# Last stage of a decoder: float values with the rounding constant are transposed, the constant goes in the copy

### What is the reference?

```python
def _weight_quant(w):
    scale = 1.0 / jnp.clip(jnp.mean(jnp.abs(w)), 1e-05)
    wq = jnp.clip(jnp.round(w * scale), -1.0, 1.0) / scale
    return w + jax.lax.stop_gradient(wq - w)
def _act_quant(x):
    scale = 127.0 / jnp.clip(jnp.max(jnp.abs(x), axis=-1, keepdims=True), 1e-05)
    xq = jnp.clip(jnp.round(x * scale), -128.0, 127.0) / scale
    return x + jax.lax.stop_gradient(xq - x)
def _bitlinear(x, w):
    return jnp.einsum('bsi,oi->bso', _act_quant(x), _weight_quant(w))
gate = jax.nn.silu(_bitlinear(x, w_gate))     # 128 -> 512
up = _bitlinear(x, w_up)                      # 128 -> 512
return _bitlinear(gate * up, w_down)          # 512 -> 128
...
x = _layernorm(x + _L1_ffn_ref(x, ...), axis=-1)
```

### What does the change do?

The rounded values are no longer freed of the constant before the transpose. TensorE transposes the float32 values with the constant in them (against a float32 identity, where it transposed bf16 values before), and ScalarE's copy out of PSUM adds minus the constant and writes bf16. VectorE's `xq` and GpSimd's `hq` go away. GpSimd, and no longer ScalarE, scales the wide values and adds the constant (`hm`). The output product moves from the end of a step to the start of the next one, the last phase moves by a step, and there are 40 steps where there were 39.

```diff
--- before.py
+++ after.py
@@ -1613,7 +1613,7 @@
 
 def bit_ffn(nc, K, out):
 
-    LAG = 7
+    LAG = 8
     C = FB // 128
     G = 4
     with ExitStack() as ctx:
@@ -1633,7 +1633,6 @@
         inv = sb("inv", [S, 2, G])
         dg = sb("dg", [S, 2, 2, G])
         xm = sb("xm", [S, 2, D])
-        xq = sb("xq", [S, 2, D], BF16)
         xqT = sb("xqT", [D, 2, S], BF16)
         gate = sb("gate", [S, 2, FB])
         h = sb("h", [S, 4, FB])
@@ -1642,7 +1641,7 @@
         inv2 = sb("inv2", [S, 2, 2])
         dh = sb("dh", [S, 4, 2])
         hm = sb("hm", [S, 2, FB])
-        hq = sb("hq", [S, 2, FB], BF16)
+        down = sb("minus_magic", [128, 1])
         hqT = sb("hqT", [128, 2, FB], BF16)
         r = sb("r", [S, 2, D])
         bn = sb("bn", [S, 6])
@@ -1651,22 +1650,26 @@
         rstd = sb("rstd", [S, 2, 1])
         xo = sb("xo", [S, 2, D])
         Bk = K.bank
-        xT_b, g_b, u_b, hT_b, y_b, w_b = Bk[0][:].bitcast(BF16), Bk[1], Bk[2], Bk[3][:].bitcast(BF16), Bk[4], Bk[5]
+        xT_b, g_b, u_b, hT_b, y_b, w_b = Bk[0], Bk[1], Bk[2], Bk[3], Bk[4], Bk[5]
+        wT_b = Bk[3][:].bitcast(BF16)
 
         wr, wsum_s, wtot_p, wp, wT_p, wT_s = sem("wr"), sem("wsum"), sem("wtot"), sem("wp"), sem("wT_ps"), sem("wT")
         am_s, step_s, inv_s, dg_s = sem("am"), sem("step"), sem("inv"), sem("dg")
-        xm_s, xq_s, xT_p, xT_s, gu_p, g_s, h_s = (sem("xm"), sem("xq"), sem("xT_ps"), sem("xT"), sem("gu_ps"),
+        xm_s, xT_p, xT_s, gu_p, g_s, h_s = (sem("xm"), sem("xT_ps"), sem("xT"), sem("gu_ps"),
                                                   sem("gate"), sem("h"))
         am2_s, step2_s, inv2_s, dh_s = sem("am2"), sem("step2"), sem("inv2"), sem("dh")
-        hm_s, hq_s, hT_p, hT_s, y_p, r_s = sem("hm"), sem("hq"), sem("hT_ps"), sem("hT"), sem("y_ps"), sem("r")
+        hm_s, hT_p, hT_s, y_p, r_s, down_s = (sem("hm"), sem("hT_ps"), sem("hT"), sem("y_ps"), sem("r"),
+                                               sem("minus_magic"))
         stat, agg, veps_s, rst, x_s, out_s = (sem("stat"), sem("agg"), sem("veps"), sem("rst"), sem("x_new"),
                                               sem("stored"))
         block = ctx.enter_context(nc.Block())
 
         @block.gpsimd
         def _(pool):
-            def body(t, p):
-                i, b = t - 6, t % 2
+            nc.gpsimd.memset(down[:], -MAGIC).then_inc(down_s, 1)
+
+            def body(t, p):
+                i, b = t - 7, (t - 7) % 2
                 if live(i, NB):
                     wait(pool, agg, i + 1)
                     nc.gpsimd.tensor_tensor(veps[:, b], mv[:, b, 1:2], K.eps[:, 0:1], ALU.add).then_inc(veps_s, 1)
@@ -1674,11 +1677,11 @@
                     nc.gpsimd.tensor_tensor(rstd[:, b], veps[:, b], K.half[:, 0:1], ALU.pow).then_inc(rst, 1)
                 i, b = t - 4, t % 2
                 if live(i, NB):
-                    wait(pool, hm_s, i + 1)
+                    wait(pool, inv2_s, i // 2 + 1)
                     wait(pool, hT_p, i - 1)
-                    nc.gpsimd.tensor_tensor(hq[:, b], hm[:, b], K.magic[:].to_broadcast([S, FB]), ALU.subtract
-                                            ).then_inc(hq_s, 1)
-                i, b = t - 6, t % 2
+                    nc.gpsimd.tensor_scalar(hm[:, b], h[:, i % 4], inv2[:, i // 2 % 2, b:b + 1], MAGIC,
+                                            ALU.mult, ALU.add).then_inc(hm_s, 1)
+                i, b = t - 7, (t - 7) % 2
                 if live(i, NB):
                     wait(pool, rst, i + 1)
                     wait(pool, out_s, (i - 1) * 16)
@@ -1742,11 +1745,11 @@
                 nc.vector.tensor_scalar(wqb[:, n], wq[:, n], -1.0, None, ALU.max).then_inc(wr, 1)
             for n in range(3):
                 dve.wait_ge(wT_p, n + 1)
-                nc.vector.tensor_copy(wT[:, n], hT_b[:, 0:FB]).then_inc(wT_s, 1)
+                nc.vector.tensor_copy(wT[:, n], wT_b[:, 0:FB]).then_inc(wT_s, 1)
 
             def body(t, p):
                 k = t // G + 1
-                i6, b6 = t - 6, t % 2
+                i6, b6 = t - 7, (t - 7) % 2
                 if live(i6, NB):
                     wait(dve, y_p, i6 + 1)
                     wait(dve, x_s, i6 - 1)
@@ -1776,10 +1779,6 @@
                     wait(dve, step2_s, pair + 1)
                     wait(dve, hm_s, (pair - 1) * 2)
                     nc.vector.reciprocal(inv2[:, pb], step2[:, pb]).then_inc(inv2_s, 1)
-                if live(t, NB):
-                    wait(dve, xm_s, t + 1)
-                    wait(dve, xT_p, t - 1)
-                    nc.vector.tensor_scalar(xq[:, t % 2], xm[:, t % 2], -MAGIC, None, ALU.add).then_inc(xq_s, 1)
                 if chain:
                     wait(dve, r_s, (pair - 3) * 2)
                     nc.vector.tensor_scalar(dh[:, pair % 4], step2[:, pb], wmean[:, 2:3], None, ALU.mult).then_inc(dh_s, 1)
@@ -1800,10 +1799,12 @@
 
         @block.scalar
         def _(act):
+            act.wait_ge(down_s, 1)
+
             def body(t, p):
                 if live(t, NB):
                     wait(act, inv_s, t // G + 1)
-                    wait(act, xq_s, t - 1)
+                    wait(act, xT_p, t - 1)
                     nc.scalar.activation(xm[:, t % 2], K.X[:, t, :], ACT.Identity, bias=K.magic[:],
                                          scale=inv[:, t // G % 2, t % G:t % G + 1]).then_inc(xm_s, 1)
                 i, b = t - 2, t % 2
@@ -1817,18 +1818,12 @@
                 if live(i, NB):
                     wait(act, xT_p, i + 1)
                     wait(act, gu_p, (i - 1) * 2)
-                    nc.scalar.copy(xqT[:, b], xT_b[:, 0:S]).then_inc(xT_s, 1)
+                    nc.scalar.activation(xqT[:, b], xT_b[:, 0:S], ACT.Identity, bias=down[:]).then_inc(xT_s, 1)
                 i, b = t - 5, (t - 5) % 2
                 if live(i, NB):
                     wait(act, hT_p, i + 1)
                     wait(act, y_p, i - 1)
-                    nc.scalar.copy(hqT[:, b], hT_b[:, 0:FB]).then_inc(hT_s, 1)
-                i, b = t - 4, t % 2
-                if live(i, NB):
-                    wait(act, inv2_s, i // 2 + 1)
-                    wait(act, hq_s, i - 1)
-                    nc.scalar.activation(hm[:, b], h[:, i % 4], ACT.Identity, bias=K.magic[:],
-                                         scale=inv2[:, i // 2 % 2, b:b + 1]).then_inc(hm_s, 1)
+                    nc.scalar.activation(hqT[:, b], hT_b[:], ACT.Identity, bias=down[:]).then_inc(hT_s, 1)
             steps(NB, LAG, body)
 
         @block.tensor
@@ -1839,12 +1834,20 @@
                 pe.wait_ge(wr, n + 1)
                 wait(pe, wT_s, n)
                 for c in range(C):
-                    last = nc.tensor.transpose(hT_b[:, 128 * c:128 * c + 128], wqb[:, n, 128 * c:128 * c + 128],
+                    last = nc.tensor.transpose(wT_b[:, 128 * c:128 * c + 128], wqb[:, n, 128 * c:128 * c + 128],
                                                K.identb[:])
                 last.then_inc(wT_p, 1)
             pe.wait_ge(wT_s, 3)
 
             def body(t, p):
+                i, b = t - 6, t % 2
+                if live(i, NB):
+                    wait(pe, hT_s, i + 1)
+                    wait(pe, r_s, i)
+                    for c in range(C):
+                        last = nc.tensor.matmul(y_b[:, 0:D], hqT[:, b, 128 * c:128 * c + 128],
+                                                wT[:, 2, 128 * c:128 * c + 128], start=(c == 0), stop=(c == C - 1))
+                    last.then_inc(y_p, 1)
                 i, b = t - 2, t % 2
                 if live(i, NB):
                     wait(pe, xT_s, i + 1)
@@ -1854,25 +1857,17 @@
                     nc.tensor.matmul(u_b[:], xqT[:, b], wT[:, 1], start=True, stop=True).then_inc(gu_p, 1)
                 i, b = t - 1, (t - 1) % 2
                 if live(i, NB):
-                    wait(pe, xq_s, i + 1)
+                    wait(pe, xm_s, i + 1)
                     wait(pe, xT_s, i)
-                    nc.tensor.transpose(xT_b[:, 0:S], xq[:, b], K.identb[:]).then_inc(xT_p, 1)
+                    nc.tensor.transpose(xT_b[:, 0:S], xm[:, b], K.ident[:]).then_inc(xT_p, 1)
                 i, b = t - 5, (t - 5) % 2
                 if live(i, NB):
-                    wait(pe, hq_s, i + 1)
+                    wait(pe, hm_s, i + 1)
                     wait(pe, hT_s, i)
                     for c in range(C):
-                        last = nc.tensor.transpose(hT_b[:, 128 * c:128 * c + 128], hq[:, b, 128 * c:128 * c + 128],
-                                                   K.identb[:])
+                        last = nc.tensor.transpose(hT_b[:, 128 * c:128 * c + 128], hm[:, b, 128 * c:128 * c + 128],
+                                                   K.ident[:])
                     last.then_inc(hT_p, 1)
-                i, b = t - 5, (t - 5) % 2
-                if live(i, NB):
-                    wait(pe, hT_s, i + 1)
-                    wait(pe, r_s, i)
-                    for c in range(C):
```

(3 more changed lines are left out.)

### What does the profiler show before the change?

The page is one execution under the profiler, slowest core; times in us unless marked ns, Lnnn a source line. Parts: engine busy times, 40 slices in busy tenths (PEclk is TensorE's granted clock), DMA queues, the critical chain, the costliest instruction groups (busy, mean ns, idle before and its releaser), DMA issues. The chain is left out here.

```text
span 1743.1 us, 36395 instructions
## 1 busy us (share of the span) xinstructions
PE 1512.0 (87%) x12020; PEld 1145.7 (66%) x12020; DVE 1348.1 (77%) x3290; ACT 1199.2 (69%) x3064; POOL 1077.4 (62%) x1410
## 2 busy tenths in 40 slices
PE   5999997689999858847999999999999999998565
PEld 3666665467777747725777777777777777776232
DVE  3777774768878658757888889889889888985685
ACT  3777774445555467537888778878888877875585
POOL 2445454247776647568677777767767777760387
PEclk9999999889999979968999999999999999999555
DMA  7200000053333100000000000000000000000000
GB/s 194 68 2 2 2 2 2 1 94 98 102 89 98 57 1 1 1 1 1 2 2 2 1 2 2 2 2 1 2 2 2 2 2 2 2 2 1 5 22 23
DMA packets 39545, 38.94 MB, mean 22 GB/s; under 512 B 7065, under 2 KB 27521, under 8 KB 39233
## 3 DMA queue, kind: packets, MB, share of 16 engines
q1 hardware_dynamic: 39360, 36.63, 8.1%
HBM read 34.39 MB, written 2.23 MB: 21 GB/s over the span
## 5 line engine op out<-in xcount | busy, mean ns | idle before, releaser
L1286 POOL TENSOR_TENSOR e_rs<-e_ssm,minus_half 128x8 f32<-128x8 f32 x192 | 330.1, 1719 | 16.0
L1460 ACT ACTIVATE e_prob<-psum,e_neg_max 128x256 f32<-128x256 f32 x512 | 236.0, 473 | 148.3 <-DVE e_neg_max L1348 111.0
L1502 PE MATMUL psum<-e_w_part,e_nT_part 128*128 128x512 f32 x960 | 293.1, 425 | 15.1 <-ACT e_v L1490 11.1
L812 POOL TENSOR_TENSOR c_hid_part<-wg,c_hid_part 128x512 fp32r<-128x512 f32 x112 | 166.2, 1502 | 93.3 <-ACT c_hid_part L871 93.3
L1348 DVE TENSOR_REDUCE e_neg_max<-psum 128x2 f32<-128x512 f32 x256 | 163.7, 681 | 68.0 <-PE psum L1547 66.2
L1502 PEld LDWEIGHTS psum<-e_w_part,e_nT_part 128*128 128x128 f32 x960 | 164.8, 193 | 46.5 <-ACT e_v L1490 18.0
L1284 POOL TENSOR_SCALAR e_ssm<-e_ss 128x8 f32<-128x8 f32 x192 | 70.2, 366 | 186.2 <-DVE e_ss L1368 186.2
L1564 PE MATMUL psum<-ident,e_prob 128*128 128x128 f32 x1024 | 161.8, 281 | 9.8 <-DVE e_probT L1354 7.7
L367 ACT ACTIVATE a_prob<-psum,a_neg_max 128x128 f32<-128x128 f32 x512 | 139.7, 390 | 19.1 <-DVE a_neg_max L303 19.1
L1362 DVE TENSOR_SCALAR e_prob<-e_prob,e_rden 128x256 f32<-128x256 f32 x512 | 146.1, 349 | 4.5
L1564 PEld LDWEIGHTS psum<-ident,e_prob 128*128 128x128 f32 x1024 | 112.5, 141 | 44.1 <-issue 40.2
(11 more groups left out here) (265 smaller groups left out, 3721.0 us busy)
## 6 DMA issues: line engine op xcount, KB each, us to landing
c_wide<-comb_rows SPq DMA_DIRECT2D x32, 256.0 KB, 3.4
c_wide<-comb_rows SPq DMA_DIRECT2D x16, 224.0 KB, 3.0
c_wide<-comb_rows SPq DMA_DIRECT2D x16, 192.0 KB, 3.2
c_wide<-comb_rows SPq DMA_DIRECT2D x16, 160.0 KB, 3.0
ctx_tok<-in_ctx SPq DMA_DIRECT2D x4, 512.0 KB, 7.0
c_wide<-comb_rows SPq DMA_DIRECT2D x16, 128.0 KB, 3.2
out_dram<-f_xo SPq DMA_DIRECT2D x32, 64.0 KB, 1.6
x_tok<-in_x SPq DMA_DIRECT2D x4, 448.0 KB, 6.8
```

The costliest lines, as they stand in the source:

```text
L812: nc.gpsimd.tensor_tensor(hidp[1][:, n % PARTS], hid[:, n % RING], hidp[0][:, n % PARTS].bitcast(F32), ALU.subtract).then_inc(hl_s, 1)
L1286: nc.gpsimd.tensor_tensor(rs[:, c], ssm[:, c], K.half[:, 0:8], ALU.pow).then_inc(rs_s, 1)
L1460: last = nc.scalar.activation(prob[:, b4, h], score[odd][:, 256 * n:256 * n + 256], ACT.Exp, bias=neg_max[:, b4, h:h + 1], accum_out=den[: ...
L1502: last = nc.tensor.matmul(dst, nTp[m][:, i % 4, src], w_p[n][:, c0:c0 + 512], start=(k == 0), stop=(k == 2))
```

### How long did it take before?

| what | value |
|---|---|
| time before, median of 3 runs | 1744.05 us (1743.17 to 1744.13) |
| the profiled execution: its own time, and its span | 1744.92 us, 1743.1 us |
| busy over the span: PE, DVE, ACT, POOL | 87%, 77%, 69%, 62% |
| window 1680 to 1710 us, busy us of 30: PE, DVE, ACT, POOL | 20.86, 24.13, 24.25, 24.33 |
| granted TensorE clock in that window | 0.50 |
| first and last `f_hq` of the steady part start at | 1638.08 us, 1734.79 us |
| GpSimd `f_veps` and `f_rstd`, 128x1, mean of one | 190 ns, 562 ns |
| GpSimd tensor_scalar 128x8 (`e_ssm`), mean of one | 366 ns |
| GpSimd tensor_tensor 128x128 (`e_x_bias`) and 128x512 (`e_qk`) | 457 ns, 1045 ns |
| VectorE `f_xq` at 1679.96 us | 0.27 us |

### What happened to the run time?

Run time stayed within half a per cent, up by 0.21%.

| what | before | after |
|---|---|---|
| time, median of 20 runs | 1744.23 us | 1747.62 us |
| range of the runs | 1742.31 to 1745.31 us | 1745.80 to 1749.03 us |
| ratio after / before, 95% interval | | 1.0021 [1.0015, 1.0027] |
| profiled execution: its own time, and its span | 1744.92 us, 1743.1 us | 1748.69 us, 1746.9 us |
| last stage, from the start of VectorE's first reduction (`f_wsum`) to the end | 1620.57 to 1743.1: 122.5 us | 1620.91 to 1746.9: 126.0 us |

The change makes the kernel 0.2% slower, 3.4 us. The profiled spans differ by 3.8 us, of which 3.5 us lie in the last stage; the other 0.3 us come from earlier stages, whose code is the same.

The account below looks back on a forecast made before the run. The prediction took GpSimd at 3.5 us a tile and TensorE at 3.3 us as new limits in the last stage; likeliest 0.4 us more a tile, times 31 12 us, plus about a microsecond of drain: 1757 us, range 1739 to 1770 us.

Parts of the forecast that it names:

- The limit that carried the forecast: Last stage, GpSimd: norm, small operations, gaps and the new 128x512 scaling at 1.8 us, so 3.5 us a tile.
- the second limit: Last stage, TensorE: product still waits for ScalarE's copy; with longer float transposes 3.3 us a tile, above 3.11 us.
- What held the kernel before: Last stage: a loop of ScalarE's copy and scaling, GpSimd's subtraction and TensorE's transposes sets 3.11 us a tile.
- The cost of GpSimd's scaling: Last stage, GpSimd: the 128x512 scaling, which no row times, estimated at 1.8 us.
- Both of my bounds: GpSimd's 128x512 scaling: 2.2 us by the tensor_scalar slope, 1.4 us with the tensor_tensor slope of 1.5 ns an element.
- TensorE's loop: Last stage: 1.29 us to the product, 1.26 and 0.11 us onward, float transposes 0.55 and 0.13 us more: 3.3 us.
- The copy: Last stage, ScalarE's copy between the transposes and the output product, counted at 0.59 us.
- The multiplier and the end: Last stage: 0.4 us more a tile times 31 is 12 us, with about a microsecond for the longer drain.
- The rival of a full clock: Last stage: scaling 1.3 us or less and TensorE's full clock; GpSimd sets 2.95 us a tile, 1739 us; faster 0.22.

### Why was the prediction right in direction and wrong in size?

The prediction gave 1757 us, 1739 to 1770 us, slower with a chance of 0.66; the time is 1747.62 us. Slower was right and the range holds the time, but the forecast increase of 13 us is nearly four times the measured 3.4 us. The limit that carried the forecast, GpSimd at 3.5 us a tile, was not there. The time got longer through the second limit that the prediction named, TensorE's own loop.

**What held the kernel before: right.** The step said that a tile takes 3.11 us because of a loop of ScalarE's copy, ScalarE's scaling, GpSimd's subtraction and TensorE's transposes. In the kernel before, moving only the output product, which is not in that loop, left a tile at 3.12 us and the kernel at 1745.37 us against 1743.71 us, although it took away TensorE's wait for the copy. There is a rival reading: the profile's chain of waits of the kernel before runs over GpSimd alone, with some 0.46 us a tile in which it waits for nothing shown. The first steps of the stage speak against it, in the timeline of the kernel before:

```profile
1638.08 1.04 POOL L1679 TENSOR_TENSOR f_hq<-f_hm,magic 128x512 bf16<-128x512 f32 x1 [18.94 <-ACT f_hm L1830]
...
1641.29 1.04 POOL L1679 TENSOR_TENSOR f_hq<-f_hm,magic 128x512 bf16<-128x512 f32 x1 [2.17 <-ACT f_hm L1830]
...
1644.40 1.04 POOL L1679 TENSOR_TENSOR f_hq<-f_hm,magic 128x512 bf16<-128x512 f32 x1 [0.94 <-ACT f_hm L1830]
```

Here GpSimd has little or nothing beside the subtraction and is idle for 2.17 and 0.94 us ahead of it, waiting for ScalarE's scaling, and the steps are already 3.21 and 3.11 us long.

**The cost of GpSimd's scaling: the step that failed.** The prediction put the new 128x512 tensor_scalar at 1.8 us, between 1.4 and 2.2 us, and made GpSimd the limit at 3.5 us a tile. It takes 0.69 us. GpSimd waits for VectorE for 1.02 us in each step, and with the scaling given back to ScalarE the changed kernel took 1746.73 us, no different. What GpSimd's limit really is shows where nothing else held the kernel, in the changed kernel with the output product put behind the small transpose: 2.26 us a tile, not 3.5. Both of my bounds started from the 0.80 us of the 128x128 normalization and added something for the larger tile. But that instruction carries two scalars per partition, and the wide scaling one and a constant: four times the elements took less time, 693 against 792 ns. Unless the second scalar makes each element dearer, at most 173 ns of the 792 are a cost per element (128/512 of 693), so a slope through it could not price the new instruction. What the second scalar costs no run here separates. A nearer row was at hand: the subtraction that the scaling replaces, of the same width, took 1.04 us. With that price GpSimd comes to 0.80 + 0.19 + 0.56 + 0.12 + 1.04 = 2.7 us a tile, and TensorE's 3.3 us would have decided.

The Trainium skill, "GPSIMD Engine Reference", section 4.1, holds GpSimd to be about two times slower than VectorE for operations with two tensor inputs and roughly at line rate with one. In these traces one input is cheaper than two on GpSimd, 693 ns beside 1045 ns with a second input of 8 values per partition repeated and 1502 ns with two full ones, all 128x512. Beside VectorE the difference is smaller than the page says: 693 against 480 ns for a multiply and add with one input, and 1045 against 682 ns for the multiplication with the repeated input.

**TensorE's loop: right, and the main cause of the outcome.** The prediction noticed that the product, though it moved to the next step, still comes right behind the transposes in TensorE's order, so that TensorE still sits out ScalarE's copy. It summed the loop to 3.3 us with the float32 transposes; the trace after has 3.30 us, with 1.06 us for the four transposes (0.61 before), 0.69 us for the copy (0.59 before) and 0.78 us of TensorE waiting for it. That the sum fits so well is partly luck: it put the five transposes at 0.68 us more where they cost 0.56 us more, and left out the copy's 0.10 us. The cause is both together, the longer transposes and the product that waits for the copy, and each was shown by a run. With the wide values in bf16 again (which does not compute the layer), the changed kernel fell to 2.97 us a tile and 1736.99 us, faster than before (ratio 0.9960). With the float32 transposes kept, and only the output product put behind the gate product, the up product and the small transpose, it fell to 2.29 us a tile and 1718.38 us (ratio 0.9851); the granted clock rose to 1.00 with it, and by an estimate from the trace (2.55 us of TensorE's work a tile at the low clock, against 3.31 us with the wait) most of this gain did not need the clock. So the change did cut the old loop, and what that freed was spent by longer transposes in a loop on TensorE that was hidden behind the old one, some 2.65 us long at the old prices (1.29 us from the start of the transposes to the start of the product, 1.26 us on to the small transpose, 0.11 us on to the next wide transposes).

**The copy: left out.** The prediction priced ScalarE's copy at its old 0.59 us. The copy that adds minus the constant takes 0.69 us, with bf16 in PSUM as with float32. The Trainium skill, "ScalarE: Activation LUTs", section "What ACT_TABLE_LOAD costs", gives an activation about 93 ns more for each operand that is a pointer to one value per partition; the trace agrees, with 586 ns for the plain copy and 687 ns for the one with a bias pointer, 101 ns apart. The copy is in all 31 steps of the loop, so by an estimate this 0.10 us makes up to 3.1 of the 3.4 us lost; no run took it out.

**The multiplier and the end: half right.** The prediction took the longer tile times 31 plus a microsecond. TensorE's loop holds the gate and up products, so its last three steps shrink to 2.24 us when these run out, where the old loop kept 3.12 us to the last tile. That gave 2.6 us back; the way from the last transposes to the end costs 0.9 us more. With TensorE's 3.3 us alone as the limit, the prediction's own sum would have come to 1744 + 31 x 0.19 + 1 = 1751 us; most of what is left to 1747.62 us is the shorter last three steps.

**The rival of a full clock: half of it held.** The strongest way to a faster time was a scaling of 1.3 us or less together with TensorE's full clock. The scaling took 0.69 us, but the granted clock stayed at 0.50 in the changed kernel, where TensorE was busy for 45.09 of 60 us with a gap of 0.78 us in each step. With that gap closed by the new order, TensorE ran for 1.92 of 2.00 us and then for a full microsecond, and the clock rose to 1.00 and stayed until about 1705 us.

### What carries over to other kernels?

When a loop over several engines is cut, look at once for the next longest loop and write it out at the new prices; here a loop of 2.65 us lay under one of 3.11 us, and the change itself lengthened the hidden one to 3.30 us. Putting a product "a step later" hides nothing if it still comes right behind the transposes in its engine's order: what counts is how much other work of that engine stands between the two while the copy is made. An instruction is better priced from the row nearest in width and kinds of operands than from the one with the same name: here the 1.04 us of the subtraction that went away was nearer to 0.69 us than anything built on the 0.80 us of the normalization.

### What did the runs show of the hardware?

- GpSimd's tensor_scalar on 128x512 float32 with one scalar per partition and one constant took 693 ns, less than the one on 128x128 with two scalars per partition (792 ns). I had expected two to three times as much.
- Four float32 transposes of 128x128 at the granted clock of 0.50 took 1.06 us against 0.61 us for bf16; at 1.00 the float32 ones took 0.66 us.
- With a wait of TensorE of 0.78 us in each step of 3.31 us the granted clock stayed at 0.50. With the wait gone it rose to 1.00 between 1640 and 1642 us and stayed until about 1705 us, with TensorE busy for 40.50 of 60 us. Ten extra matmuls at the beginning of the stage had it at 1.00 from 1630 to 1636 us, and it fell to 0.50 before 1638 us, ahead of the regular steps.
- Adding a constant in ScalarE's copy out of PSUM cost 0.10 us for 128x512 (586 to 687 ns), whatever the type of the values in PSUM.
- VectorE's `f_xq`, a tensor_scalar of 128x128, took 0.27 us in the kernel before, where it started after GpSimd's subtraction had ended. With only the output product taken later in the kernel before, it started at 1679.66 us, during that subtraction (from 1679.33 us, 1.04 us long), and took 0.79 us. No run separates the cause.
